# Second layer norm of a transformer block in groups of two tiles instead of four

### Which function is being tuned?

```python
h = _layernorm(x, axis=-1) * (1 + ca) + sa
x = x + ga * _L0_attn_ref(h, Wq, Wk, Wv, Wo)      # ends in o @ Wo.T
h = _layernorm(x, axis=-1) * (1 + cb) + sb
x = x + gb * _L0_ffn_ref(h, ...)                  # 8 experts, 2 for each token
# the ffn begins with the gate:
scores = xf @ gate_w.T + gate_b + bias
top_scores, top_idx = jax.lax.top_k(scores, TOP_K)
```

### What does the change do?

The mixing stage takes groups of two tiles (SUP = 2 inside the function) with four groups in a loop body of still eight tiles. LEAD follows from it: TensorE runs project(l + 5) where it ran project(l + 7). The layer norm's small buffers hold two tiles, its chain is run 16 times instead of 8, and ScalarE takes the root once in two tiles. Rings, PSUM banks, loads and stores are as before.

```diff
--- before.py
+++ after.py
@@ -850,8 +850,10 @@
 
 def mix_and_gate(nc, mixer, x, o_dram, rows_bc, top_v, top_i, out, h2_dram, w2, zero_set, fetch):
     RX, RH, RT, RO, RP = 8, 4, 2, mixer.RO, 4
+    SUP = 2
+    GROUPS = 4
     LEAD = SUP + RP - 1
-    BODY = 2 * SUP
+    BODY = GROUPS * SUP
     with ExitStack() as ctx:
         m = Mem(nc, ctx)
         idn, wo, gw, gbs, ot = mixer.idn, mixer.wo, mixer.gw, mixer.gbs, mixer.ot
@@ -1004,13 +1006,13 @@
                     nc.vector.tensor_copy(top_i[:, bass.ds(k, 1), :], index[:, s:s + 1, 0:2]).then_inc(kept_i, 1)
 
                 def body(n, more):
-                    for u in range(2):
-                        ahead = u == 0 or more
-                        after = (n, SUP) if u == 0 else (n + 1, 0)
+                    for u in range(GROUPS):
+                        ahead = u < GROUPS - 1 or more
+                        after = (n, (u + 1) * SUP) if u < GROUPS - 1 else (n + 1, 0)
                         if ahead:
                             for j in range(SUP):
                                 residual(after[0], after[1] + j)
-                            ln.deviation(nc, dve, n * 2 + u + 1)
+                            ln.deviation(nc, dve, n * GROUPS + u + 1)
                         for j in range(SUP):
                             if ahead:
                                 norm(after[0], after[1] + j)
@@ -1047,11 +1049,11 @@
                     act.dma_start(h2_dram[bass.ds(k * P, P), 0:DM], hn[:, l % RH, :]).then_inc(h_out[l % RH], 16)
 
                 def body(n, more):
-                    for u in range(2):
+                    for u in range(GROUPS):
                         for j in range(SUP):
                             transposed(n, u * SUP + j)
-                            if j == 0 and (u == 0 or more):
-                                ln.root(nc, act, n * 2 + u + 1)
+                            if j == 0 and (u < GROUPS - 1 or more):
+                                ln.root(nc, act, n * GROUPS + u + 1)
 
                 ln.root(nc, act, 0)
                 with act.Fori(0, NT // BODY - 1) as n:
```

### What does the profiler show before the change?

How to read it: one execution, slowest core, us unless ns; L and a number is a source line. 1 busy time by engine, 2 the same in 40 slices (tenths; PEclk the granted TensorE clock), 3 DMA queues, 4 the chain that set the end, 5 groups by cost and what they waited for, 6 DMA issues and landing times. The chain is left out here.

```text
span 2022.9 us, 48500 instructions
## 1 busy us (share of the span) xinstructions
PE 1892.9 (94%) x17507; PEld 1368.3 (68%) x17508; DVE 1468.4 (73%) x3267; ACT 1244.5 (62%) x2380; POOL 306.3 (15%) x360
## 2 busy tenths in 40 slices
PE   6899899999999999999999999989983699999996
PEld 3455588888888888888888888855552355555553
DVE  3433388888888888888888888847675566666665
ACT  3334499999999999999999999921112422222221
POOL 0100000200000000000000000010000144444442
PEclk9899899999999999999999999999985699999998
DMA  7464213221121121212221313026657155555553
GB/s 282 155 197 139 94 47 96 48 55 45 37 63 40 37 66 34 69 33 49 51 51 31 72 31 93 10 82 224 213 194 231 40 93 93 94 95 90 91 95 62
DMA packets 118601, 183.09 MB, mean 91 GB/s; under 512 B 19544, under 2 KB 70744, under 8 KB 115616
## 3 DMA queue, kind: packets, MB, share of 16 engines
q1 hardware_dynamic: 76896, 94.31, 17.6%
q0 software_dynamic: 20768, 48.33, 12.1%
q10 hardware_dynamic: 20736, 37.76, 5.1%
HBM read 115.31 MB, written 65.03 MB: 89 GB/s over the span
## 5 line engine op out<-in xcount | busy, mean ns | idle before, releaser
L807 PE MATMUL a_t<-a_idn,a_xs 128*128 128x128 f32 x4352 | 630.6, 277 | 3.9 <-ACT a_pt L746 2.0
L730 ACT ACTIVATE a_xs<-a_xs,a_mn 128x1664 f32<-128x1664 f32 (+15 forms) x512 | 613.4, 1199 | 9.5 <-DVE a_mn L681 5.8
L681 DVE CUSTOM_DVE_ANT_0 a_xs<-a_s,a_dist 128x1024 f32<-128x1024 f32 (+7 forms) x512 | 497.7, 982 | 102.3 <-PE a_s L782 99.5
L807 PEld LDWEIGHTS a_t<-a_idn,a_xs 128*128 128x128 f32 x4352 | 494.9, 141 | 109.0 <-issue 49.0
L746 ACT ACTIVATE a_pt<-a_t 128x512 f32<-128x512 f32 x704 | 409.0, 595 | 84.0 <-PE a_t L807 79.5
L782 PE MATMUL a_s<-a_kp,a_qp 128*128 128x512 f32 (+3 forms) x1280 | 447.4, 415 | 8.2 <-DVE a_mn L681 3.5
L691 DVE COPY a_pt<-a_t 128x512 f32<-128x512 f32 x384 | 264.1, 688 | 57.7 <-PE a_t L807 55.7
L819 PE MATMUL a_o<-a_pt,v_all 128*32 128x128 f32 x8704 | 290.9, 275 | 0.0
L819 PEld LDWEIGHTS a_o<-a_pt,v_all 128*32 128x32 f32 x8704 | 221.9, 109 | 61.7 <-issue 47.0
L782 PEld LDWEIGHTS a_s<-a_kp,a_qp 128*128 128x128 f32 x1280 | 205.0, 192 | 26.9 <-DVE a_mn L681 21.7
L681 DVE CUSTOM_DVE_ANT_0 a_xs<-a_s,a_dist,a_mn 128x1024 f32<-128x1024 f32 (+7 forms) x256 | 207.0, 809 | 1.1 <-PE a_s L782 1.0
(11 more groups left out here) (149 smaller groups left out, 1570.2 us busy)
## 6 DMA issues: line engine op xcount, KB each, us to landing
a_qp<-q_dram SPq DMA_DIRECT2D x256, 128.0 KB, 3.4
g_wo<-x SPq DMA_DIRECT2D x32, 256.0 KB, 4.5
q_dram<-p_hi ACTq DMA_DIRECT2D x32, 256.0 KB, 2.6
q_dram<-p_lo ACTq DMA_DIRECT2D x32, 256.0 KB, 3.7
a_kp<-k_dram SPq DMA_DIRECT2D x32, 256.0 KB, 6.2
o_dram<-a_os POOLq DMA_DIRECT2D x128, 64.0 KB, 1.8
g_ot<-o_dram SPq DMA_DIRECT2D x32, 256.0 KB, 4.1
g_xt<-x SPq DMA_DIRECT2D x32, 256.0 KB, 2.8
```

The costliest lines, as they stand in the source:

```text
L681: nc.vector.tensor_tensor_reduce(out=xs[:, n % XR, r, row:row + b - a], in0=sp_ps[hs % 2][:, 0:b - a], in1=dst[:, off + a:off + b], scale= ...
L730: nc.scalar.activation(xs[:, n % XR, r, a:b], xs[:, n % XR, r, a:b], ACT.Exp, scale=-1.0, bias=mn[:, n % XR, r, 1 + small:2 + small], accu ...
L807: last = nc.tensor.transpose(bank(n, b)[:, r * P:(r + 1) * P], xs[:, n % XR, r, b * P:(b + 1) * P], idn[:])
```

### What were the times without the change?

| | before |
|---|---|
| median of 3 executions | 2022.01 us (2021.07 to 2022.63) |
| profiled execution, its own time | 2024.96 us |
| its span, first to last instruction | 2022.9 us |
| TensorE busy over the span | 1892.9 us (94%) |
| VectorE busy over the span | 1468.4 us (73%) |
| mean granted TensorE clock | 0.959 |
| mixing: first projection starts | 1336.7 us |
| mixing: first seven projections | 27.04 us from 1336.68 |
| mixing: last projection begins, last norm (L122) begins | 1493.83 us, 1512.09 us |
| VectorE, four tiles: last g_stats ends, first g_hn begins | 1501.38 us, 1503.39 us |
| VectorE, one residual and its statistics, start to start | 1.32 us |
| mixing, VectorE: waits of the norm (L122) for a store of g_hn | 17.3 us in 10 waits |
| window 1510 to 1530 us: TensorE busy, granted clock | 13.06 of 20 us, 0.50 |

### Did it help?

About level: a run takes 0.44% less time than it did.

The changed kernel took 2014.41 us, the median of seven executions (2011.23 to 2016.36); the kernel before took 2023.35 us in the same comparison (seven executions, 2021.07 to 2024.51). The ratio is 0.9956, with a 95% interval of 0.9946 to 0.9966: 9 us faster. The forecast was 2010 us, with a range of 2004 to 2018.

What follows compares the result with a forecast made beforehand. TensorE was taken to bound mixing. Savings of 11.5 us (g_ot waits and slow matmuls) and 4.5 us (tail), less 4 us of VectorE stalls, gave -12 us: 2010 us, range 2004 to 2018.

Steps and rivals of the forecast that it cites:

- The direction and the place: Mixing, bounded by TensorE: time saved at the g_ot waits and the tail; faster by over 0.2% had chance 0.87.
- The waits for g_ot, with the slow matmuls behind them: TensorE in mixing: nearly all 9.7 us of waits go, with some 4 us of slow matmuls; 10 to 13 us saved.
- 17.3 us of store waits: VectorE's waits for g_hn's own stores: they go, as it norms two tiles ahead, but lay off the path.
- The tail: After the last projection: five tiles left instead of seven, at 3.51 us each; about 4 to 5 us saved.
- The term that was off in size: VectorE in mixing: 9.44 us a pair, no margin left; stalls of 0.1 to 0.2 us a tile, 3 to 5 us lost.
- The way to slower: VectorE bounds mixing at 5.4 us or more a tile, through root waits and gates: 19 us lost, 2025 us; slower 0.05.

### Why was the prediction right?

The main cause of the measured outcome: with projections five tiles ahead instead of seven, TensorE no longer waits for the loads of the attention output g_ot. Before, it waited 9.7 us in four waits, and the projections after the two long ones took 6.28 and 5.39 us where 3.60 is the time at the full clock (granted clock over them 0.58 and 0.68), 4.5 us more. One of those loads was issued at 1404.49 us, right behind a quarter of the weights at 1403.54, and the projection that needed it began at 1412.13. When the loads of g_ot alone were moved two tiles earlier in the queue, and groups and lead left as they were, the kernel went from 2025.15 to 2017.13 us (ratio 0.9965, 0.9953 to 0.9978). The change itself took the same kernel to 2014.39 us beside it (ratio 0.9954); in the comparison in which the result was measured, from 2023.35 to 2014.41 us, the ratio was 0.9956 (0.9946 to 0.9966). Moving the loads two tiles later in the changed kernel cost 4.0 us and brought 5.7 us of the waits back. Beyond this the change wins some 4 us in the tail and the other delays of the middle stretch, and gives 9.6 us back on VectorE, which it made the bound.

- **The direction and the place were right.** Nearly the whole gain lies in mixing, 189.12 us before and 177.29 and 178.83 us in two traces of the changed kernel.
- **The waits for g_ot, with the slow matmuls behind them,** were put at 11.5 us. The waits went as forecast. Alone the cure is worth 7 to 8 us, as behind the load of g_ot stood a second transfer: VectorE's wait for the store of the normed tile g_hn. The prediction called those 17.3 us of store waits off the path, and that step was wrong. With the loads moved alone, one of 3.75 us led through a late residual to 2.13 us of TensorE's idle time and a projection of 5.39 us. That is 3.9 us of the 9.9 that the middle stretch still lost; for the rest no run gives the cause. The changed kernel has neither wait. That the store waits went because it norms two tiles ahead instead of four follows from its order of work; no run changed that alone.
- **The tail** was forecast to be worth 4 to 5 us. It went from 31.97 to 25.83 us, and the two tiles moved out of it cost 2 x 1.12 us in the middle: 3.9 us. It is a little small, because the wait for the next group's root comes twice in the tail (2.13 and 2.87 us) where it came once (4.18 us).
- **The term that was off in size is VectorE's.** The prediction added 9.44 us for a pair of tiles on VectorE, just TensorE's 9.44, and allowed 3 to 5 us for small stalls. The trace shows 10.52: residuals 2.73, the chain 2.24 (forecast 1.8), norm and choice of two tiles 5.55 (forecast 5.0). Chain and norm were priced from the last groups of the kernel before, behind its loop, at 2.0 us for four tiles and 2.50 a tile; inside the loop the same trace has 2.38 and 2.85, and the changed kernel 2.85 and 2.70 a tile. VectorE is therefore the bound after the first eight tiles, and the middle stretch of 26 steps took 132.8 us instead of 26 x 4.72 + 0.5 = 123.2: 9.6 us lost, twice what was allowed. Without the four operations that refine the reciprocal root the stretch took 123.34 us and the kernel 2004.67 us, 9.7 us less than the changed kernel beside it; the same cut in the kernel before gave 2023.39 against 2022.95 us (ratio 0.9998, 0.9987 to 1.0008). So VectorE had room before and has none now, and the change itself used it up.
- **The sum came out partly by luck.** The first trace of the changed kernel has 11.8 us off the stage. The first stretch gives 8.2 (two projections fewer ahead of the first transposes, 7.2 us at the full clock; the second trace has 6.6), the tail 6.1, and the two tiles more in the middle cost 9.4: together 4.9, where 4.5 was forecast. In the middle the 16.5 us that before lost beyond its 24 steps are gone, where 11.5 was forecast, and 9.6 us of new loss on VectorE have come, where 4 was forecast. These two misses, 5.0 and 5.6 us, nearly cancel. The second trace has 10.3 us, the medians 9 us, the forecast was 12.
- **The way to slower** that was named had VectorE as the bound at 5.4 us a tile, through root waits and gates that hold each other up in every pair. VectorE did become the bound, at 5.24 us a tile, but by its own work: in the pair of 10.52 us it waited 0.27 us for a root. The 5.4 us would have cost 19 us and so the gain; the loss was 9.6.

Could the shorter lead have been had without the smaller groups? With projections six tiles ahead and groups of four the kernel took 2037.83 us, ratio 1.0074. TensorE waits 3.0 us in every group for a copy that ScalarE does only after the next group's root. In this order of work group size and lead have to be changed together; another order of ScalarE's copy and root was not tried.

The Trainium skill, in "DMA: Bandwidth & Descriptors", section "Issuing engines are not separate DMA queues", states that transfers issued by different engines run on the same 16 DMA engines and interleave. The trace fits that: in the kernel before, the store of g_hn, issued by ScalarE, took 2.3 us to land in the median and up to 7.4 us, and the load of g_ot, issued by SyncE, 3.1 us and up to 8.0, in a stage in which both run side by side with the weights. In the changed kernel the longest took no less, 9.0 us for a store and 9.5 for a load, and nothing waits for either. So the transfers did not become faster; loads and stores alike got more time.

### What carries over to other kernels?

How far ahead each engine runs sets two things at once: how late a load may land, and how early a slot's store must have landed. A shorter lead can be worth more than a longer one, where the time between a slot coming free and its next use is what runs out beside a burst of other transfers.

When a batch of small operations is halved, add up the time of the engine that runs them from rows inside the loop, not behind it, and compare with the pace of the bound engine before calling it off the path. A cut that gives nothing in the kernel before can be worth 10 us after the change, so try it again afterwards.

### What did the runs show of the hardware that was not expected?

A short idle time of TensorE is sometimes followed by matmuls at a lower clock and sometimes not. In the changed kernel's first trace a projection after a wait of 1.40 us took 3.60 us, at a granted clock of 1.00; in the second trace, for the same tile, the granted clock over the projection was 0.68:

```profile
1447.81 0.73 PE L940 MATMUL g_tp<-g_idn,g_hn 128*128 128x128 f32 x4 [1.39 <-DVE g_hn L131]
...
1448.34 5.26 PE L932 MATMUL g_pp<-g_wo,g_ot 128*128 x8
```

The granted clock of the middle stretch was 1.00 in the first and 0.97 in the second trace, and both stretches took 132.8 and 132.7 us. The two slow projections of the second one (5.29 and 5.26 us) cost nothing that can be seen, since VectorE set the pace: in the steps after them TensorE did not have to wait for the norm. In this stretch, with another engine as the bound, the clock was not a loss of its own. The Trainium skill, in "TensorE: Matmul & The Clock Gate", section "HAM oscillation — how this bites in real kernels", describes how waits inside a loop send the array back to half speed; the waits of 4.39 and 4.11 us in the kernel before, with projections of 6.28 and 5.39 us at granted clocks of 0.58 and 0.68 after them, agree with that.
